# The values of an attention layer as three F32R products of split operands, with the moments of each row tile taken one tile earlier

## The diff under test

Three products for the values, another order of the reads.

An FP32 product of the values becomes three F32R products: the turned operand and the weights are each split into a rounded half (`yv_hi`, `wv_hi`, by ScalarE) and the rest (`yv_lo`, `wv_lo`, by GpSimd), and high by high, high by low and low by high are added in PSUM. All four value pieces of a turn are evicted by ScalarE, twice each, where two of the four were VectorE's, once each. The moments of a tile's raw rows are taken by VectorE one tile earlier; the reads stand after steps 0, 3, 6 and 8 instead of 0, 3, 6 and 9, and VectorE's second part of a tile is in the step of its read. The ring of `p_y` has five buffers instead of six and the value tile one instead of two; the third attention value buffer lies at another address. A few places in the mixed stage's tables move.

```diff
- 'W': {'load': -0.23, 'low': 0, 'delta': 1.26, 'gates': 2.51, 'loadx': 3.16, 'scale': 4.46, 'sum': 5.28, 'x': 6.48},
+ 'W': {'load': -0.03, 'low': 0, 'delta': 1.26, 'gates': 2.51, 'loadx': 3.16, 'scale': 4.46, 'sum': 5.28, 'x': 6.73},
  'E': {'mean': 8.68,
        'turn0': 9.86,
        'turn1': 10.81,
        'spread': 12.99,
-       'down0': 13.1,
        'turn2': 14.0,
+       'down0': 14.04,
        'down1': 14.24,
-       'turn3': 14.33,
+       'turn3': 14.28,
...
  'FIRST': {'loado': -2,
-           'load': -0.5,
            'wod': 1.37,
+           'load': 1.64,
...
-           'turn2': 8.39,
-           'turn3': 8.4,
+           'turn2': 8.91,
+           'turn3': 8.92,
            'read0': 9.76,
            'read1': 9.87,
            'read2': 10.15,
-           'read3': 10.65,
+           'read3': 11.25,
...
-       7: 34.81,
+       7: 35.34,
...
-       2: 91.84,
+       2: 91.72,
...
-        XR, YR = 2, 6
+        XR, YR = 2, 5
...
-        wq = sb("p_wqkv", [P, 3 * HCH, H])
+        wq = sb("p_wqk", [P, 2 * HCH, H])
+
+        wv_hi = sb("p_wv_hi", [P, HCH, H], F32R)
+        wv_place = place[0]
+        wv = sb("p_wv", [P, HCH, H])
+        place[0] = wv_place
+        wv_lo = sb("p_wv_lo", [P, HCH, H], F32R)
...
-        yT = sb("p_yT", [P, RD1 * HCH, BLK])
+        yT = sb("p_yT", [P, 2 * HCH, BLK])
+
+        yv_hi = sb("p_yvT_hi", [P, HCH, BLK], F32R)
+        yv_place = place[0]
+        yv = sb("p_yvT", [P, HCH, BLK])
+        place[0] = yv_place
+        yv_lo = sb("p_yvT_lo", [P, HCH, BLK], F32R)
...
-        p_v = [sb(f"p_v{i}", [P, TB, H]) for i in range(2)]
+        p_v = sb("p_v", [P, TB, H])
...
-        a_v = [sb(f"a_v{i}", [P, TPB, P]) for i in range(VR)]
+        a_v = [sb(f"a_v{i}", [P, TPB, P]) for i in range(VR - 1)]
         assert place[0] <= reads_end
+        a_v.append(sb(f"a_v{VR - 1}", [P, TPB, P]))
...
-        READ_AT = {3 * t: (t, 0) for t in range(TB)} | {3 * t + 1: (t, 1) for t in range(TB)}
+
+        READ_AT, Y_AT = {0: 0, 3: 1, 6: 2, 8: 3}, {1: 0, 4: 1, 7: 2, 9: 3}
+
+        MOMENTS_AT = {0: 1, 3: 2, 6: 3, 10: 4}
+
+        def moments_at(blk, step):
+            tiles = [0] if (blk, step) == (0, 0) else []
+            tiles += [MOMENTS_AT[step]] if step in MOMENTS_AT else []
+            return [i for i in ((blk + 1) * TB + t for t in tiles) if i < NT]
+
+        def read_at(blk, step, table):
+            return [(blk + 1) * TB + table[step]] if blk + 1 < NBLK and step in table else []
...
                 for q in range(TB):
-                    pe.wait_ge(wkv_loaded, 16)
+                    pe.wait_ge(wvhi_ready, HCH)
+                    pe.wait_ge(wvlo_ready, HCH)
                     pe.wait_ge(emptied[4 + q], v_before(blk))
                     for ic in range(HCH):
-                        k = 2 * HCH + ic
-                        pe.wait_ge(emptied[4 + k % 4], turn1_before(blk, k) + 1)
-                        m = nc.tensor.matmul(ps[:, 4 + q, :], yT[:, k, P * q:P * q + P], wq[:, k, :],
-                                             start=(ic == 0), stop=(ic == HCH - 1))
+                        pe.wait_ge(yvhi_ready, HCH * blk + ic + 1)
+                        pe.wait_ge(yvlo_ready, HCH * blk + ic + 1)
+                        for j, (yh, wh) in enumerate(((yv_hi, wv_hi), (yv_hi, wv_lo), (yv_lo, wv_hi))):
+                            m = nc.tensor.matmul(ps[:, 4 + q, :], yh[:, ic, P * q:P * q + P], wh[:, ic, :],
+                                                 start=(ic == 0 and j == 0), stop=(ic == HCH - 1 and j == 2))
                     m.then_inc(v_mm, 1)
                     yield
...
-                    if blk + 1 < NBLK and step in READ_AT and READ_AT[step][1] == 0 and (blk, step) != (0, 0):
-                        read((blk + 1) * TB + READ_AT[step][0])
+                    for i in read_at(blk, step, READ_AT):
+                        if i > TB:
+                            read(i)
...
-                    if blk + 1 < NBLK and step in READ_AT:
-                        t, part = READ_AT[step]
-                        (read_b if part else read_a)((blk + 1) * TB + t)
+                    for i in moments_at(blk, step):
+                        read_a(i)
+                    for i in read_at(blk, step, READ_AT):
+                        read_b(i)
...
-                for k in range(0, RD1 * HCH, 2):
+                for k in range(0, 2 * HCH, 2):
                     b = 4 + k % 4
                     act.wait_ge(turn1_mm, 12 * blk + k + 1)
                     act.wait_ge(v_mm, 4 * blk)
                     S.activation(yT[:, k, :], ps[:, b, :], ACT.Identity, bias=bet1[:, k:k + 1],
                                  scale=gam1[:, k:k + 1]).then_inc(emptied[b], 1)
+                for ic in range(HCH):
+                    k = 2 * HCH + ic
+                    act.wait_ge(turn1_mm, 12 * blk + k + 1)
+                    S.activation(yv_hi[:, ic, :], ps[:, 4 + ic, :], ACT.Identity, bias=bet1[:, k:k + 1],
+                                 scale=gam1[:, k:k + 1]).then_inc(yvhi_ready, 1)
+                    S.activation(yv[:, ic, :], ps[:, 4 + ic, :], ACT.Identity, bias=bet1[:, k:k + 1],
+                                 scale=gam1[:, k:k + 1]).then_inc(emptied[4 + ic], 1)
+                if blk == 0:
+                    for ic in range(HCH):
+                        act.wait_ge(wkv_loaded, 32)
+                        S.activation(wv_hi[:, ic, :], wv[:, ic, :], ACT.Copy).then_inc(wvhi_ready, 1)
...
-                act.wait_ge(v_stored[blk % 2], 16 * (blk // 2))
-                S.activation(p_v[blk % 2][:, q, :], ps[:, 4 + q, :], ACT.Copy).then_inc(emptied[4 + q], 1)
+                act.wait_ge(v_stored, 16 * blk)
+                S.activation(p_v[:, q, :], ps[:, 4 + q, :], ACT.Copy).then_inc(emptied[4 + q], 1)
...
-                    if blk + 1 < NBLK and step in READ_AT and READ_AT[step][1]:
-                        read_b((blk + 1) * TB + READ_AT[step][0])
+                    for i in read_at(blk, step, Y_AT):
+                        read_b(i)
...
+            def lower(blk):
+                for ic in range(HCH):
+                    pool.wait_ge(emptied[4 + ic], turn1_before(blk, 2 * HCH + ic) + 1)
+                    pool.wait_ge(yvhi_ready, HCH * blk + ic + 1)
+                    G.tensor_tensor(yv_lo[:, ic, :], yv[:, ic, :], yv_hi[:, ic, :].bitcast(F32),
+                                    ALU.subtract).then_inc(yvlo_ready, 1)
...
+                lower(blk)
+                if blk == 0:
+                    for ic in range(HCH):
+                        pool.wait_ge(wvhi_ready, ic + 1)
+                        G.tensor_tensor(wv_lo[:, ic, :], wv[:, ic, :], wv_hi[:, ic, :].bitcast(F32),
+                                        ALU.subtract).then_inc(wvlo_ready, 1)
...
+                        if i + 2 < NT:
+                            load(i + 2)
                     if step < 8 and step % 2:
                         store_qk(blk, step // 2)
-                    if blk + 1 < NBLK and step in READ_AT and READ_AT[step][1]:
-                        i = (blk + 1) * TB + READ_AT[step][0] + 2
-                        if i < NT:
-                            load(i)
```

More of the change, by code:

```diff
@@ L285, in program @@
         tab = [sb(f"p_cos_sin{i}", [P, 2, BLK]) for i in range(2)]
-        yT = sb("p_yT", [P, RD1 * HCH, BLK])
-        rt = sb("p_rope", [P, 2, 4, BLK])
+        yT = sb("p_yT", [P, 2 * HCH, BLK])
[4 more added lines that the diff above has]
+        yv_lo = sb("p_yvT_lo", [P, HCH, BLK], F32R)
+        rt_place = place[0]
+        rt = sb("p_rope", [P, 2, 4, BLK])
+        rt_end, place[0] = place[0], rt_place
+        posi = sb("p_pos_i", [P, T // 8], I32)
+        ang = sb("p_angle", [P, T // 8])
+        kk = sb("p_turns", [P, T // 8])
+        sn = sb("p_sine", [P, 2, T // 8])
+        assert place[0] <= rt_end
+        place[0] = rt_end
         hi = sb("p_rope_hi", [P, 2, 2, BLK], F32R)
         lo = sb("p_rope_lo", [P, 2, 2, BLK], F32R)
-        p_v = [sb(f"p_v{i}", [P, TB, H]) for i in range(2)]
+        p_v = sb("p_v", [P, TB, H])
         p_st = sb("p_stats", [P, 2, 4, 6])
@@ L298, in program @@
         ones1 = sb("p_ones", [P, P])
-        posi = sb("p_pos_i", [P, T // 8], I32)
         invf = sb("p_inv_freq", [P, 1])
         cf = sb("p_causal_f32", [P, P])
-        ang = sb("p_angle", [P, T // 8])
-        kk = sb("p_turns", [P, T // 8])
-        sn = sb("p_sine", [P, 2, T // 8])
         place[0] = keep
@@ L452, in program @@
             sem(n) for n in ("qk_mm", "v_mm", "rotated", "hi_ready", "lo_ready"))
-        split_stored, v_stored = sems("split_stored", 2), sems("v_stored", 2)
+        split_stored, v_stored = sems("split_stored", 2), sem("v_stored")
+        wvhi_ready, wvlo_ready = sem("wvhi_ready"), sem("wvlo_ready")
+        yvhi_ready, yvlo_ready = sem("yvhi_ready"), sem("yvlo_ready")
         slot_loaded, v_loaded = sems("slot_loaded", NS), sems("v_loaded", 3)
@@ L557, in qkv @@
                     if w:
```

(22 more changed lines are left out.)

## The computation

```python
def rat_read(res, W, gamma, beta, num_outputs):
    b, l, _ = res.shape
    x = res.reshape(b, l, H, C)
    y = jnp.einsum('blhc,hoc->bloh', x, W)
    mu = y.mean(-1, keepdims=True)
    var = y.var(-1, keepdims=True)
    yn = (y - mu) * jax.lax.rsqrt(var + EPS)
    yn = yn * gamma.reshape(num_outputs, H) + beta.reshape(num_outputs, H)
    return yn.reshape(b, l, num_outputs * H)
...
q, k, v = jnp.split(qkv_in, 3, axis=-1)
q = jnp.einsum('bli,oi->blo', q, qkv_w[0]).reshape(b, l, NH, HD)
k = jnp.einsum('bli,oi->blo', k, qkv_w[1]).reshape(b, l, NH, HD)
v = jnp.einsum('bli,oi->blo', v, qkv_w[2]).reshape(b, l, NH, HD)
```

## Where the time went without the edit

| what | before |
|---|---|
| median of 3 runs (lowest to highest) | 1648.54 us (1648.3 to 1649.51) |
| the profiled execution's own time | 1652.79 us |
| its span in the trace | 1651.0 us |
| TensorE busy in the span | 1548.6 us (94%) |
| VectorE / ScalarE / GpSimd busy | 1138.4 / 906.3 / 338.8 us |
| TensorE's share of the chain that ended last | 75% |
| mean granted TensorE clock | 0.97 |
| TensorE busy from 40 to 240 us | 195.24 of 200 us |

### Profiler output for the unedited kernel

One profiled execution on the slowest core, in us unless ns is written; L12 is line 12 of the kernel. 1 busy time (PEld: TensorE's weight loads), 2 busy tenths in 40 slices (PEclk: granted clock), 3 DMA queues, 4 the chain that ended last, 5 costly groups with the idle time before them and its releaser, 6 DMA issues.

```text
span 1651.0 us, 24981 instructions
## 1 busy us (share of the span) xinstructions
PE 1548.6 (94%) x9430; PEld 1162.4 (70%) x9430; DVE 1138.4 (69%) x1790; ACT 906.3 (55%) x1672; POOL 338.8 (21%) x327
## 2 busy tenths in 40 slices
PE   7999999999999996799999999899999999999986
PEld 6565655666666664768899787798878798885554
DVE  7877764888888877743473884983786965636767
ACT  5334234888888875454453575653657644552443
POOL 1434435555443510020001000012000001001000
PEclk9999999999999998589999999999999999999997
DMA  9658567999988837267666767567766667656632
GB/s 361 222 193 303 187 168 231 286 292 278 261 221 201 231 108 265 98 221 240 220 194 214 260 238 243 184 224 226 279 236 206 240 194 232 217 179 220 220 144 102
DMA packets 129624, 364.81 MB, mean 221 GB/s; under 512 B 15968, under 2 KB 45280, under 8 KB 114144
## 3 DMA queue, kind: packets, MB, share of 16 engines
q1 hardware_dynamic: 129216, 363.08, 68.0%
q10 hardware_dynamic: 288, 0.13, 0.0%
HBM read 277.04 MB, written 86.11 MB: 220 GB/s over the span
## 4 chain that ended last, share of the span: by engine, by line
PE 75%; DVE 14%; ACT 7%; issue 3%; DMA 1%; POOL 1%; SPq 0%; DVEq 0%; ACTq 0%
PE ps L1655 21%; PE ps L1667 8%; PE ps L562 7%; PE ps L1055 5%; PE ps L1042 4%; PE ps L1078 4%; PE ps L1680 4%; PE ps L1567 3%; ACT a_p L1157 3%; PE ps L1613 3%; PE ps L1552 3%; PE ps L1625 3%; PE ps L1598 3%; PE ps L521 2%; DMA p_x<-in_x 1%
## 5 line engine op out<-in xcount | busy, mean ns | idle before, releaser
L1655 PE MATMUL ps<-m_y_split,m_win 128*128 128x512 f32 x1536 | 374.7, 397 | 2.9 <-issue 2.9
L1655 PEld LDWEIGHTS ps<-m_y_split,m_win 128*128 128x128 f32 x1536 | 284.6, 189 | 63.9 <-issue 7.0
L1099 DVE TENSOR_REDUCE a_negmax<-ps 128x1 f32<-128x640 f32 (+7 forms) x176 | 180.6, 1026 | 60.8 <-PE ps L1045 59.8
L1157 ACT ACTIVATE a_p<-ps,a_negmax 128x128 f32<-128x128 f32 (+7 forms) x256 | 188.6, 750 | 28.9 <-DVE a_negmax L1099 26.6
L1667 PE MATMUL ps<-m_wods,m_y_split 128*128 128x316 f32 x768 | 176.6, 319 | 1.1 <-DVE m_hT L1855 0.6
L1893 ACT ACTIVATE m_turned<-ps 128x512 f32<-128x512 f32 x128 | 75.3, 596 | 164.6 <-PE ps L1552 146.8
L1055 PE MATMUL ps<-ident,a_p 128*128 128x128 f32 x1152 | 157.6, 275 | 1.4 <-DVE a_pT L1112 1.2
L1042 PE MATMUL ps<-a_k,a_q 128*128 128x512 f32 (+3 forms) x384 | 124.2, 403 | 16.8 <-ACT a_p L1157 15.0
L1667 PEld LDWEIGHTS ps<-m_wods,m_y_split 128*128 128x128 f32 x768 | 126.7, 190 | 5.2 <-issue 3.2
L1055 PEld LDWEIGHTS ps<-ident,a_p 128*128 128x128 f32 x1152 | 123.7, 141 | 3.4 <-DVE a_pT L1112 1.9
L2040 POOL TENSOR_TENSOR m_scale<-m_scale,mhalf 128x2 f32<-128x2 f32 x16 | 12.0, 747 | 516.7 <-DVE m_scale L1791 516.7
(11 more groups left out here) (219 smaller groups left out, 2998.9 us busy)
## 6 DMA issues: line engine op xcount, KB each, us to landing
m_win<-mlp_in_split SPq DMA_DIRECT2D x128, 512.0 KB, 4.2
m_wods<-mlp_out_split SPq DMA_DIRECT2D x96, 316.0 KB, 3.3
m_wod<-in_wod1T SPq DMA_DIRECT2D x64, 316.0 KB, 3.2
p_xT<-in_xT SPq DMA_DIRECT2D x16, 1024.0 KB, 9.5
p_x<-in_x SPq DMA_DIRECT2D x16, 1024.0 KB, 10.6
a_q<-qk_split SPq DMA_DIRECT2D x64, 256.0 KB, 6.8
a_k<-qk_split SPq DMA_DIRECT2D x128, 128.0 KB, 7.0
mlp_in_split<-a_w_two SPq DMA_DIRECT2D x32, 512.0 KB, 5.7
```

The lines of the kernel that those rows point to most:

```text
L1099: V.tensor_reduce(negmax[:, n % 4, 0:len(units[n][3])], by_head(n, score_banks(n)), AX_X, ALU.max, negate=True).then_inc(max_ready, 1)
L1157: m = S.activation(dst[:, j, :], src[:, j, :], ACT.Exp, bias=negmax[:, n % 4, j:j + 1], accum_out=rsum[:, si % 2, q * 4 + hh:q * 4 + hh + 1])
L1655: m = nc.tensor.matmul(bank_of("m", blk, step), win[s][:, wl, ic, :], y[k], start=(ic == 0 and p3 == 0), stop=(ic == HCH - 1 and p3 == 2))
```

## Expected

TensorE was taken to bound the projections, busy 195 of 200 us. Three block ends at 3.5 us, plus 2.35 for the last block's values, less 1.5 for the first turn, gave 11.4 us less: 1637 us, 8 in 10 between 1630 and 1643.

## On the chip

Run time stayed within half a per cent, down by 0.2%.

The kernel before takes 1649.49 us and the changed one 1646.34 us (medians of 20 runs each; 1646.64 to 1656.47 and 1643.40 to 1649.85). The ratio is 0.998, 95% interval 0.9972 to 0.9988: the change saves 3.3 us (2.0 to 4.6), where 11.4 were forecast.

A forecast was written before the change was run, and what follows sets the result against it.

The forecast's parts named there:

- The mixed stage's small moves I take as nothing.: Mixed stage, after the moved places in its tables: no effect on the time, within 2 us either way.
- 3.5 us less for each of three block ends: Ends of the first three projection blocks: next queries start 3.5 us earlier, at about 163.9 instead of 167.4 after block 1.
- GpSimd's splits stay off the path.: Projections, at each turn: GpSimd's added splitting work was claimed to add nothing to the path.
- the turn waits for TensorE itself: Block 1's end: p_y ready at 157.8 us, TensorE's values end at 158.5, so only TensorE and value copies hold the turn.
- Centring to scales: VectorE's chain to the last tile's p_y at block 1's end: taken to last 5.8 us, as before.
- 2.35 us for the last block's values: Last projection block: F32R value products instead of FP32 save 2.35 us, a block's share of 9.4 us.
- 1.5 us more for each turn: Turn at every block: ScalarE evicts all four value pieces twice, 0.77 us each, delaying the next query product about 1.5 us.
- The rival that was named: Projection turns: ScalarE and GpSimd fall behind, holding PSUM banks some 5 us a block; 1660 us; slower given 0.04.

## Review

### Why the prediction was wrong

It forecast 1637 us, 11.4 less; the kernel took 1646.34, 3.3 less by the ratio. The direction held and the size did not. The main cause is twofold: the moved places in the mixed stage's tables, counted as nothing, cost about 4 us, and the first block of the projections became longer instead of shorter, because VectorE now waited there for raw rows that had not landed and, behind that, for GpSimd. By the times of kernels without the one and the other, they account for 6.9 to 8.8 us of the 8.1 that are missing (3.6 to 4.1 for the first, 3.3 to 4.7 for the second; each difference is uncertain by some 2 to 3 us). The traces of the projections alone say a little more for the second: they end 5.0 us earlier instead of 11.4.

- **"The mixed stage's small moves I take as nothing."** This is the first main cause. The new tables of the mixed stage alone, put into the kernel before, made it 4.0 us slower by the ratio (interval 2.3 to 5.6; medians 1653.10 against 1648.16 us); taken out of the changed kernel, they gave back 3.6 us by the medians (1642.73 instead of 1646.34) and 4.1 by the ratios. Which of the moved places does it was not found: the traces show the stretches from the first MLP block to the second and on to the last about 1 us longer each, and the last stretch 2.6 to 2.8 us shorter.
- **"3.5 us less for each of three block ends" and "GpSimd's splits stay off the path."** This is the second. In block 0, the first 512 rows, neither held: the queries of the next block began at 108.09 us instead of 105.07, 3.0 later, where 2.0 earlier was forecast (3.5 for the block end, less 1.5 for the first turn). That is 5 us. The forecast asked when x is needed, and not when it lands. With the moments one tile ahead, VectorE waited 4.2 and 3.9 us for x in block 0, the first time ahead of its first rotation; the delay reached the load of tile 7, the block's last to be read, through the store that stands before it in SyncE's queue, and so the last tile's scaled rows were ready only at 102.46 us. TensorE sat idle 2.4 us on the way and ran its next read at half clock, 7.0 instead of 3.5 us, but only about 0.9 us of that reached the scaled rows: the same projections with the old tables had this read at full clock, and their next queries began at 108.34 us, again behind the scaled rows. The order alone, with FP32 values, waited 3.5 us for x and still took 58.3 us for block 0 against 58.9; there TensorE's longer values covered most of the wait. And GpSimd's split of the value weights held up a reciprocal root, so that VectorE waited 5.0 us for it; this showed only when the moments were put late in block 0, which alone moved the next queries just 1.3 us (1645.05 us). With both taken away, on top of the old tables, the next queries began at 101.72 us and the kernel took 1638.06 us instead of 1642.73: 4.7 us, or 3.3 by the ratios. Block 0 then took 55.1 us from its first queries to the next, where 55.4 were forecast.
- **Blocks 1 and 2: the right path, a size a little too large.** They take 59.5 us each where they took 62.3, which is 2.8 less and not 3.5. The step that failed is "the turn waits for TensorE itself": the turn still waited for the last tile's scaled rows, which came 0.9 us after TensorE's values in block 1. Centring to scales was taken as 5.8 us, as before, and took 6.85, because a 128x1 product of VectorE took 1.08 us there instead of 0.04, up to the end of a GpSimd split. VectorE's chain to the last tile's scaled rows was rightly named as what set their ends: the three-product values alone, with the old order, left TensorE waiting 2.8 us at each of the three block ends and took 1652.55 us against 1649.65, slower than before; the order alone took 1646.07; the two together, with the old tables, 1642.73. By these medians the products pay 3.3 us once the order is changed and cost 2.9 us without it, part of the 2.9 by a lower clock after the waits.
- **"2.35 us for the last block's values": held.** The last block's FP32 values took 13.73 us in the chain and its 48 F32R products take 11.15, while its queries and keys take 27.73 instead of 27.47; the block is 2.32 us shorter. By the Trainium skill, page FP8 and Floating Point Precision, section TensorE Precision Notes, a true FP32 product makes four passes through the array. The trace agrees roughly, as the FP32 product's 13.73/16 = 0.86 us is 3.7 times the F32R product's 0.232. The three products together cost 0.70 us, about four fifths of the FP32 one.
- **"1.5 us more for each turn": too large.** The first query product of the changed kernel started at 47.05 us instead of 46.14, 0.9 later, and with the old tables at 46.67, 0.5 later. At the end of block 1 the last stretch of the turn, up to the next queries, takes 5.09 us instead of 4.38.

The sum itself was close to right for a kernel without the two faults: with the old tables and block 0 freed the kernel takes 1638.06 us, where the forecast was 1637. The rival that was named (ScalarE and GpSimd fall behind at each turn, 1660 us) was right that GpSimd's splits can stand in the way: for 5.0 us in block 0, where the weights are split too, and for 1 us in blocks 1 and 2, where a split of rotated halves holds up VectorE's 128x1 product. TensorE's waits for ScalarE's second evictions were 0.3 us at most.

What stays open: which of the moved places costs the 4 us, and how the gain in block 0 divides between the later moments and the spread split of the weights.

### What to carry to other kernels

To bring a stage's work one step ahead needs its data one step ahead: before counting the gain in the steady blocks, look up when the loads of the first block land, and what waits behind the engine that will now wait for them (here a store, and behind it the next load). Work that is done once, like the split of the weights, still stands in an engine's program order: placed ahead of a tiny operation that another engine needs, it can cost its full length (here 4.9 us of splits and a wait of 5.0). And a cheaper product on TensorE is worth nothing while another engine's chain sets the end of the block; shorten that chain first. Before calling a slow stretch the cost, look up what the engine would have waited for without it: TensorE's read at half clock lost 3.5 us, and at full clock the scaled rows it then waited for would have been only some 0.9 us earlier. "Small moves" in an order table are a term of the sum as well: here they cost about 4 us, more than the 3.3 that the whole change gained.

### What the runs showed of the hardware

- An idle gap of 2.4 us (84.7 to 87.1 us) was followed by 7 us at a granted clock of 0.52, where it had been 1.00: 32 matmuls of 96 columns took 7.04 us instead of 3.54, so the clock cost this read 3.5 us beside the 2.4 us of the wait itself. Not every gap does it: with the three-product values alone, in the old order, TensorE waited 2.8 us at each of three block ends, and the 36 matmuls of 128 columns soon after took 5.59, 4.38 and 7.03 us.
- A VectorE product of 128x1 with both operands in SBUF took 0.12 or 0.13 us, or up to 1.22 when a GpSimd operation on 128x512 was under way. In the kernel before, each of the six that took 1.22 us ended within 0.03 us of the end of that operation.
- The same 321 matmuls of one stretch, in the same order of stages, took between 74.9 and 81.9 us in eight traces, at mean clocks of 0.77 to 0.79 and 0.70 at the two ends.
- A 1024 KB load of x asked for at 34.28 us, behind the weights and tables, landed after 18.6 us; one asked for at 71.24 us took 11.0 us, and the median of the 16 is 10.5.
